# Ten zero products at the front, and the last sum of a mixture-of-experts layer built in PSUM

## What was changed

The constant `WARM_UP` goes from 8 to 10. In the expert stage the output is gathered by token in two PSUM banks. ScalarE writes x (both residuals) there ahead of expert 12. The down products of experts 0 to 30 are summed with the features on the partitions as before, and are copied to SBUF once expert 30 is in. The last expert's down product is computed by token, with its activations as the weights of the product, and added into the two banks. Then the copied sum is multiplied by the identity and added into the same banks, in place of the turn. The layer norm reads its input from PSUM, and VectorE's addition is gone.

```diff
-WARM_UP, GN_WARM, LN_WARM = 8, 5, 6
+WARM_UP, GN_WARM, LN_WARM = 10, 5, 6
+SUM_AT = 12
...
-        SH_BANK = (H2_BANK, MISC)
+        SH_BANK = LAST_BANK = (H2_BANK, MISC)
...
+                if e == SUM_AT:
+
+                    act_e.wait_ge(z["x12"], 1)
+                    act_e.wait_ge(z["act"], SPREAD)
+                    for k in range(BT):
+                        nc.scalar.copy(ps[:, LAST_BANK[k], 0:D], x2[:, k, :]).then_inc(z["x12_ps"], 1)
                 gate(e)
...
-            act_e.wait_ge(z["down"], E)
+            act_e.wait_ge(z["down"], E - 1)
             nc.scalar.copy(yT[:], ps[:, Y_BANK, 0:BLK]).then_inc(z["yT"], 1)
...
-            v.wait_ge(z["x12"], 1)
             for k in range(BT):
                 v.wait_ge(z["y_ps"], k + 1)
-                v.tensor_tensor(x2[:, k, :], x2[:, k, :], ps[:, (MISC, UG_BANK)[k], 0:D], ALU.add).then_inc(z["x3"], 1)
-            for k in range(BT):
-                v.wait_ge(z["x3"], k + 1)
-                v.bn_stats(stats[:, k, :], x2[:, k, :]).then_inc(z["stats"], 1)
+                v.bn_stats(stats[:, k, :], ps[:, LAST_BANK[k], 0:D]).then_inc(z["stats"], 1)
...
-                v.tensor_scalar(x2[:, k, :], x2[:, k, :], mv[:, k, 0:1], rstd[:, k:k + 1], ALU.subtract, ALU.mult).then_inc(z["final"], 1)
+                v.tensor_scalar(x2[:, k, :], ps[:, LAST_BANK[k], 0:D], mv[:, k, 0:1], rstd[:, k:k + 1], ALU.subtract, ALU.mult).then_inc(z["final"], 1)
...
             def down(e):
                 pe.wait_ge(z["act"], e + 1)
-                mm(ps[:, Y_BANK, 0:BLK], inputs.w_down[:, e, :], act[:, e % ACT_RING, :], start=(e == 0), stop=(e == E - 1)).then_inc(z["down"], 1)
+                if e < E - 1:
+                    mm(ps[:, Y_BANK, 0:BLK], inputs.w_down[:, e, :], act[:, e % ACT_RING, :], start=(e == 0), stop=(e == E - 2)).then_inc(z["down"], 1)
+                    return
+                pe.wait_ge(z["x12_ps"], BT)
+                for k in range(BT):
+                    mm(ps[:, LAST_BANK[k], 0:D], act[:, e % ACT_RING, k * P:(k + 1) * P], inputs.w_down[:, e, :], start=False, stop=False, skip_group_check=True)
...
             pe.wait_ge(z["yT"], 1)
             for k in range(BT):
-                tr(ps[:, (MISC, UG_BANK)[k], 0:P], yT[:, k * P:(k + 1) * P], ident[:]).then_inc(z["y_ps"], 1)
+                mm(ps[:, LAST_BANK[k], 0:D], yT[:, k * P:(k + 1) * P], ident[:], start=False, stop=True, skip_group_check=True).then_inc(z["y_ps"], 1)
```

More of the change, by code:

```diff
@@ L1528, in experts @@
         UG_BANK, H2_BANK, Y_BANK, MISC = 0, 5, 6, 7
-        SH_BANK = (H2_BANK, MISC)
+        SH_BANK = LAST_BANK = (H2_BANK, MISC)
         names = ("rms x2T_ps x2T_sb logits h2 h2T_ps h2T_hi h2T_lo logits_ps top chain chosen gates gexp share3 shareT_ps shareT_sb share_out share_in0 share_in1 w_hi w_lo_dve w_lo_pool "
-                 "ug_ps sh_ps silu gated act down yT y_ps x12 x3 stats var rstd final outd").split()
+                 "ug_ps sh_ps silu gated act down yT y_ps x12 x12_ps stats var rstd final outd").split()
         z = {n: sems.enter_context(nc.semaphore("e_" + n)) for n in names}
```

## The program it belongs to

```python
x = L0_attn_x                                    # (2, 1024, 128)
x = _layernorm(x + _L0_attn_ref(x, ...))         # 16 heads of 8, softmax over all 1024 keys, group norm, Wo
x = _layernorm(x + _L0_ffn_ref(x, ...))
# the second one: windowed attention (16 heads of 64), then 32 experts, top 4
#   x  = x + (y @ proj_w + proj_b);  h2 = _rmsnorm(x, ffn_norm_w)
#   u, g = split(h2 @ wu);  acc = acc + ce[:, None] * (silu(g) * u @ wd)   for each expert
#   return x + acc
def _layernorm(x, axis=-1, eps=1e-05):
    m = jnp.mean(x, axis=axis, keepdims=True)
    v = jnp.var(x, axis=axis, keepdims=True)
    return (x - m) / jnp.sqrt(v + eps)
```

## Baseline

| | |
|---|---|
| time, median of 3 runs | 274.54 us (273.96 to 275.09) |
| profiled execution: time, span of the slowest core | 274.73 us, 272.9 us |
| TensorE, VectorE, ScalarE, GpSimd busy | 95%, 80%, 76%, 26% of the span |

### One profiled run, no edit

One profiled execution on the slowest core, in us unless ns is written; L12 is line 12 of the kernel. 1 busy time (PEld: TensorE's weight loads), 2 busy tenths in 40 slices (PEclk: granted clock), 3 DMA queues, 4 the chain that ended last, 5 costly groups with the idle time before them and its releaser, 6 DMA issues.

```text
span 272.9 us, 6733 instructions; the slowest of 8 cores (269.1 to 272.9 us)
## 1 busy us (share of the span) xinstructions
PE 259.1 (95%) x2452; PEld 123.0 (45%) x2452; DVE 217.0 (80%) x436; ACT 207.9 (76%) x458; POOL 71.3 (26%) x129
## 2 busy tenths in 40 slices
PE   7999999999989999999999999999998999999991
PEld 2433332222223232222222333355666887899990
DVE  0648899999989999999999992136996728988762
ACT  2757699999989999999999999922599936755410
POOL 8041000000030432343033130004677402622001
PEclk9999999999999999999999999999999999999999
DMA  5374115335665100000000000000840000389400
GB/s 153 110 242 158 58 33 163 83 116 136 189 186 148 22 4 1 3 0 4 3 1 2 1 3 2 4 2 3 223 143 2 4 1 2 41 232 279 112 0 19
DMA packets 19976, 19.72 MB, mean 72 GB/s; under 512 B 2996, under 2 KB 17028, under 8 KB 19940
## 3 DMA queue, kind: packets, MB, share of 16 engines
q1 hardware_dynamic: 19224, 18.83, 25.1%
q10 hardware_dynamic: 720, 0.46, 0.7%
HBM read 15.64 MB, written 3.31 MB: 69 GB/s over the span
## 4 chain that ended last, share of the span: by engine, by line
PE 70%; issue 11%; DVE 6%; ACT 6%; DMA 3%; POOL 1%; SPq 0%; POOLq 0%; DVEq 0%; ACTq 0%
PE ps L772 22%; PE ps L751 13%; PE ps L728 9%; PE ps L685 3%; PE ps_w L1356 2%; ACT e_ring L486 2%; PE ps L693 2%; PE ps_w L1303 2%; PE ps_e L1778 2%; DMA q_stack<-shiftT 2%; DMA w_attn<-in_w_attn 2%; PE ps_w L1322 1%; PE ps_w L1373 1%; ACT probs L1144 1%; PE ps_e L1761 1%
## 5 line engine op out<-in xcount | busy, mean ns | idle before, releaser
L585 DVE TENSOR_REDUCE neg_parts<-ps 128x2 f32<-128x1024 f32 x112 | 128.6, 1215 | 2.9 <-PE ps L728 2.8
L486 ACT ACTIVATE e_ring<-ps 128x512 f32<-128x512 f32 x224 | 121.6, 595 | 7.8 <-PE ps L751 5.9
L772 PE MATMUL ps<-e_ring,v_stage 128*32 128x256 f32 x1024 | 81.2, 391 | 0.8 <-ACT o_raw L454 0.8
L751 PE MATMUL ps<-q_stack,k_stack 50*128 50x512 bf16 x256 | 49.7, 386 | 1.4 <-DMA q_stack<-shiftT 1.1
L728 PE MATMUL ps<-k_stack,q_stack 48*128 48x512 bf16 x256 | 48.5, 379 | 0.9 <-ACT m_over L441 0.5
L772 PEld LDWEIGHTS ps<-e_ring,v_stage 128*32 128x32 f32 x1024 | 20.5, 108 | 42.6 <-ACT e_ring L486 30.7
L751 PEld LDWEIGHTS ps<-q_stack,k_stack 50*128 50x128 bf16 x256 | 12.3, 92 | 52.1 <-DVE neg_parts L585 28.8
L339 POOL CAST shift<-neg_top 128x8 bf16<-128x8 f32 x15 | 2.8, 189 | 106.7 <-DVE neg_top L555 97.0
L1612 ACT ACTIVATE silu<-ps_e 128x256 f32<-128x256 f32 x32 | 12.3, 384 | 14.7 <-PE ps_e L1765 14.5
L1761 PE MATMUL ps_e<-h2T_hi,w_hi 128*128 128x256 f32 x48 | 17.7, 368 | 0.0
L728 PEld LDWEIGHTS ps<-k_stack,q_stack 48*128 48x128 bf16 x256 | 14.2, 93 | 7.3 <-issue 1.7
(11 more groups left out here) (227 smaller groups left out, 375.3 us busy)
## 6 DMA issues: line engine op xcount, KB each, us to landing
w_raw<-in_L_ffn_W_up SPq DMA_DIRECT2D x6, 512.0 KB, 7.8
share_all<-share_rows SPq DMA_DIRECT2D x6, 512.0 KB, 6.0
w_down<-in_L_ffn_W_down SPq DMA_DIRECT2D x4, 512.0 KB, 4.9
qk_rows<-parts SPq DMA_DIRECT2D x4, 384.0 KB, 3.1
k_stack<-qk_rows SPq DMA_DIRECT2D x14, 96.0 KB
q_stack<-qk_rows SPq DMA_DIRECT2D x12, 96.0 KB
qk_rows<-parts SPq DMA_DIRECT2D x4, 256.0 KB, 3.3
parts<-in_L_ffn_W_up SPq DMA_DIRECT2D x4, 256.0 KB, 5.7
```

The lines of the kernel that those rows point to most:

```text
L486: nc.scalar.activation(e_ring[:, i % E_RING, a, :], ps[:, BANK_OF["s", i, a], :], ACT.Exp).then_inc(z["e_done"], 1)
L585: v.tensor_reduce(neg_parts[:].rearrange("p r t c a -> p (r t c) a")[:, at, :], m_slot(b), AX.X, ALU.max, negate=True).then_inc(z["m_read" ...
L751: m = mm(ps[:, bank, :], k_stack[rows, pair, kt * P:(kt + 1) * P], q_stack[rows, pair, 512 * qc:512 * qc + 512], start=True, stop=True)
L772: m = mm(ps[row:row + 32, bank, at:at + 256].rearrange("p (t q) -> p t q", t=2), v_stage[:, kt, 2 * V_ORDER.index(pair) + a, :], e, start= ...
```

## Measured

New time over old: 0.9941, so faster.

| | before | after |
|---|---|---|
| time, median of 20 runs each | 274.55 us | 272.94 us |
| ratio, 95% interval | | 0.9941 (0.9923 to 0.996) |
| profiled execution: time, span of the slowest core | 274.73, 272.9 us | 272.00, 270.2 us |
| latest start of the main loop on any core | 17.88 us | 16.04 us |
| last silu to the end of the span, over the 8 cores | 9.40 to 9.52 us | 8.76 to 8.88 us |

The change made the kernel faster by 0.59%, which is 1.6 us (1.1 to 2.1).

A forecast was written before the change was run, and what follows sets the result against it. The prediction took TensorE, busy for 95% of the span, as the bound, and at the front as the chain itself. 274.54 - 1.4 (front) - 0.6 (end) = 272.5 us, range 271.0 to 273.9.

The forecast's parts named there:

- both mechanisms: Front: two more zero products fill TensorE's idle gap, clock rises sooner, 1.4 us; end: copy hidden, adds vanish, net 0.6 us.
- the gain at the front: Before the main loop: filling the gap brings the clock up near 6 us on cores 0 to 3, saving 1.4 us.
- Each core's delay at the front is passed on: First projection to main loop: TensorE never waits, so savings pass on; every core then takes 254.5 to 255.6 us.
- the 0.1 us that was charged: Front of core 0: overrun of the two extra zero products, 0.1 us off its 0.66 + 0.76 = 1.4 us gain.
- 0.3 us on one core: Front of core 1: loss of 0.3 us to overrun of the extra zero products.
- The caution about the gap: Front: core 5's clock rose despite 0.87 us of idling, a warning that the gap is not all.
- The end, 0.6 us: End of kernel: hidden yT copy and vanished adds, against two more product pieces; net 0.6 us saved.
- 0.37 us for the copy: End of kernel: the yT copy, 0.37 us, is hidden behind the last expert's product.
- the 0.12 us that was charged: End of kernel: cost of two more product pieces of 0.12 us, set against the savings.
- ScalarE's two copies: At expert 12: they fall where ScalarE has over 30% idle, and cost nothing.

## Afterwards

### Why the prediction was right, and where it was off

Forecast were 272.5 us and a range of 271.0 to 273.9 us, from a saving of 1.4 us at the front and 0.6 us at the end. Measured were 272.94 us and a saving of 1.6 us (1.1 to 2.1). The direction and both mechanisms held; the gain at the front was probably sized too large.

**Main cause.** TensorE starts at 1.2 GHz. With eight zero products it then idled for up to 0.9 us until the weights landed, and on some cores this put the rise to 2.4 GHz off, so that three to five of the eight pieces of the projections ran at the lower level (an estimate from their times: a pair took 2.08 us at the lower level and 1.02 us at the upper; the rise then falls at 9 to 10.4 us). With ten products the gap is mostly filled, and the clock was up by some 7 us on every core. The change of this one constant, alone, took 0.9 us (0.1 to 1.7) off the time: ratio 0.9967, medians 273.18 against 274.3 us. In the profiles of the four kernels with a gap (the kernel before, the one with the new sum alone, the one with the sum in PSUM alone, and one with ten products of which two wait for the first inputs) 11 of 32 cores started their main loop between 17.2 and 17.9 us; with ten products in one go (two kernels) none of 16 started after 16.11 us.

**That it is the gap and not the number of products** is shown by the cores one by one. In all six profiles 14 cores idled 0.5 us or more while the clock was still down, and 11 of them were late. The other 34 cores were never late: neither the 11 that did only eight products but idled less than 0.5 us, nor the 7 that idled longer, up to 1.53 us, after the clock had come up. The kernel that does the same ten products with the last two held until the inputs are there still had two late cores of eight, one of them with the lower level lasting beyond 8.29 us. Its time, 273.98 us against 273.18 us for ten in one go (medians of the comparable executions), proves less: its projections also start later (5.42 to 6.62 us against 4.87 to 5.55 us). Against the kernel before it is too wide to say anything (ratio 0.9999, 0.9963 to 1.0034).

**Each core's delay at the front is passed on.** This step held: what follows the main loop's start took 254.5 to 255.6 us on all cores of the kernel before, late or not, and the cores with late clocks were the slowest in every profile with a gap.

**The step that was probably mis-sized: 1.4 us at the front.** It was worked out from core 0 of one execution, against a core whose clock rose in time, and put down as the gain of the kernel. Measured was 0.9 us; the interval (0.1 to 1.7) does not exclude 1.4. The saving on a late core was not overrated: from profile to profile the main loop of core 0 starts 2.04 us earlier and the latest start of any core 1.8 us earlier. Nor did the ten products delay that core by the 0.1 us that was charged: its projections began at 5.42 us, 5.58 before. What was left out lies between one core and the time of the kernel. First, the time is that of the slowest of eight cores, and which cores are late changes from execution to execution: only 16% of the cores of the kernel before had spans above 271.6 us, and in 8 of 32 executions none had. Second, the long part from the main loop to the last silu scatters by itself, from 245.0 to 246.3 us over the cores of all six profiles. With the late cores gone this decides: the slowest core with ten products alone (271.7 us) had its clock up in time and the longest such part of its eight cores, 246.24 us. Third, where the weights land early the extra products cost time. The prediction charged 0.1 us for delay, and 0.3 us on one core; over all cores the middle span rose by 0.3 us (270.3 to 270.6 us), while the slowest core's median fell by 1.1 us (272.5 to 271.4 us). The change cuts off the late cores and pays with the usual ones.

**The caution about the gap** was right: one core in the profile before had idled 0.87 us and its clock still rose in time. A gap of 0.5 us or more with the clock still down preceded all 11 late rises, but 3 of the 14 cores with such a gap were not late. The Trainium skill, page "TensorE: Matmul & The Clock Gate", Part 1, states that the monitor behind the clock is free-running and does not start with the kernel, so that the number of slow products varies from run to run. The traces agree that it varies: with ten products in one go they took from 3.65 us (core 4) to 4.45 us (core 0) in one execution, all starting at 1.18 us. That a gap therefore does harm only where it falls badly is a reading of this, which no run here tests.

**The end, 0.6 us**, held: from the last silu to the end of the span it was 9.40 to 9.52 us on the 8 cores and became 8.76 to 8.88 us. The new sum alone took 0.7 us off the time (from 1.6 less to 0.1 more). A kernel with the sum in PSUM (the memory that TensorE writes its sums to), but the copy still after the last expert, stood at 9.20 to 9.29 us: 0.42 us of the gain is the hidden copy and 0.22 us the addition that VectorE no longer does. The prediction had 0.37 us for the copy. The addition had delayed the first statistics by 0.40 us; about half came back as costs. The four product pieces reach the statistics 0.10 us later than the two turns reached the addition (from 266.92 to 267.45 us, 0.53; before, from 267.38 to 267.81 us, 0.43), which is the 0.12 us that was charged. And VectorE takes longer to read PSUM, which the sum had left out: 0.52 us for the two statistics (0.48 from SBUF) and 0.73 us for the two scalings (0.60), so that the stretch from the first statistics to the end grew from 4.73 to 4.84 us (medians of the 8 cores). The Trainium skill, page "VectorE: DVE Perf Modes", Specifications, places VectorE closer to SBUF than to PSUM; these rows agree in direction, and do not show the reason.

**ScalarE's two copies** cost nothing that can be seen: 0.27 us each at 238 us, where TensorE was busy without a break from 236 to 256 us on all eight cores.

### What to carry to other kernels

When an engine's clock depends on what it did just before, look at every core, not at the slowest one: a difference of 2 us that begins in the first ten microseconds on some cores is a sign that the start sometimes misses the rise. Filling a short wait with products of no use paid here because the time is that of the slowest core, even though it cost the usual core a little. Size the filler so that it reaches the usual landing of the data; only eight and ten products were tried here. And before a saving on one core is put down for the kernel, ask how often a core is in that state and what the next slowest core will be. At the end of a kernel, let the copy of a sum start before its last term and add this term on the other side of the copy. And take the gain of such a change from the spread over many executions: one pair of profiles here showed 2.7 us where 1.6 us was measured over many.

### What the runs showed of the hardware

- Eight products of 512 columns took 3.60 us at the front and 1.90 us later in the same trace. The granted clock in the profile's rows read 1.00 in both places: it does not show this lower level, only the durations do.
- Idling after the clock had come up left it up, on 7 of 7 cores with 0.51 to 1.53 us of it. Where TensorE idled 0.53 to 1.03 us before it had come up, it rose only at 9 to 10.4 us on 11 of 14 cores (estimated from the times of the projections); on all other cores it was up by some 7 us.
- When the first projection can start, which mostly waits for the first weights, varies from core to core of one execution by a microsecond: from 4.66 to 5.69 us in the kernel before.
- The same two statistics instructions of VectorE took 0.48 us from SBUF and 0.52 us from PSUM, the same two scalings 0.60 and 0.73 us (128x128 fp32 each).
